# A token scan's chunk boundary: eight stores instead of 32, and outer products in four row tiles

### What does this kernel compute?

```python
def step(carry, tok):
    slots, St = carry
    q = tok @ sb_wq + sb_bq
    a = softmax(einsum('bd,bnd->bn', q, slots) / scale, -1)
    read = einsum('bn,bnd->bd', a, slots)
    slot_out = read @ sb_wo + sb_bo
    wr = tok @ sb_ww + sb_bw
    g = sigmoid(a)[..., None]
    slots = (1 - g) * slots + g * (a[..., None] * wr[:, None, :])
    ...
    for l in range(2):
        ...                       # gated update of St, layer norm of xh
    supd = ba[..., None] * xh[:, None, :] @ sup_w + sup_b
    g2 = sigmoid(ba)[..., None]
    slots = (1 - g2) * slots + g2 * supd
    out = slot_out + xh @ op_w + op_b
    return ((slots, St), out)
```

### What does the change do?

The reads of one group of four steps and one kind are stored by one transfer with four slots in its access pattern, where there was one transfer for each slot: 8 stores and the one of `kdelta` for a chunk, not 32 and that one. The outer products are formed from 32 rows at a time, the diagonal blocks alone: 32 products of 32 rows, 128 output partitions and 64 columns, in an order that goes round four row tiles and four banks, where there were 8 of 128 rows and 256 columns. A bank now holds eight neighbouring sequences, so the add into `base_T` is contiguous; all four banks are signalled at the last round.

```diff
                     for j in range(J):
                         for k in range(2):
-                            for i in range(CH // J):
-                                slot = 2 + 2 * i + 1 - k
-                                sp.dma_start(mem.kappa[k][bass.ds(c * CH + J * i + j, 1), :, bass.ds(c * CH, CH)].rearrange("s b t -> (s b) t"),
-                                             reads[B * j:B * j + B, slot, :]).then_inc(S["reads_stored"], 16)
+                            sp.dma_start(mem.kappa[k][bass.ds(c * CH, CH), :, bass.ds(c * CH, CH)].rearrange("(i j) b t -> j b i t", j=J)[j, :, :, :],
+                                         reads[B * j:B * j + B, 3 - k::2, :]).then_inc(S["reads_stored"], 16)
...
-                sp.wait_ge(S["reads_stored"], 16 * 33 * Z.CHUNKS + 1)
+                sp.wait_ge(S["reads_stored"], 16 * 9 * Z.CHUNKS + 1)
...
-                    for g in range(4):
-                        for q in range(2):
-                            mm = pe.matmul(outer[g][:, 256 * q:256 * q + 256], rows[:, 2 * g + q, :], coefs_T[:, 2 * g + q, :], start=True, stop=True)
-                        mm.then_inc(S["outer_done"], 1)
+                    for q in range(8):
+                        for g in range(4):
+                            mm = pe.matmul(outer[g][:, N * q:N * q + N], rows[32 * g:32 * g + 32, q, :], coefs_T[32 * g:32 * g + 32, q, N * g:N * g + N], start=True, stop=True)
+                            if q == 7:
+                                mm.then_inc(S["outer_done"], 1)
...
                         dve.wait_ge(S["outer_done"], c * 4 + g + 1)
-                        add(by4(base_T[:, :, :])[:, :, 2 * g:2 * g + 2, :], outer[g][:, :].rearrange("p (q g n) -> p g q n", q=2, g=4),
-                            by4(kept_T[:, :, :])[:, :, 2 * g:2 * g + 2, :]).then_inc(S["base_ready"], 1)
+                        add(base_T[:, 8 * g:8 * g + 8, :], outer[g][:, :].rearrange("p (q n) -> p q n", q=8), kept_T[:, 8 * g:8 * g + 8, :]).then_inc(S["base_ready"], 1)
...
-                            dve.wait_ge(S["reads_stored"], c * (16 * 33) + 1)
+                            dve.wait_ge(S["reads_stored"], c * (16 * 9) + 1)
```

### What does the profiler show before the change?

The page is one execution under the profiler, slowest core; times in us unless marked ns, Lnnn a source line. Parts: engine busy times, 40 slices in busy tenths (PEclk is TensorE's granted clock), DMA queues, the critical chain, the costliest instruction groups (busy, mean ns, idle before and its releaser), DMA issues. The chain is left out here.

```text
span 5741.9 us, 99590 instructions
## 1 busy us (share of the span) xinstructions
PE 3460.7 (60%) x30334; PEld 2547.7 (44%) x30335; DVE 3199.0 (56%) x12081; ACT 1487.8 (26%) x6136; POOL 537.8 (9%) x629
## 2 busy tenths in 40 slices
PE   6773104999234666757676666767576588208860
PEld 4442003776122554545454554545454456106640
DVE  3335422554453878868687878868685543621111
ACT  2221001333121323323232323323232254102210
POOL 0000471000661000000000000000000000040022
PEclk8886557999665555555555555555555587559985
DMA  5102113222321010010101010010101000014431
GB/s 162 45 0 75 40 49 90 77 78 81 105 88 39 17 31 18 19 30 17 32 17 32 17 31 19 19 30 17 32 17 55 32 1 0 1 37 121 134 104 30
DMA packets 357848, 264.06 MB, mean 46 GB/s; under 512 B 92452, under 2 KB 310741, under 8 KB 355349
## 3 DMA queue, kind: packets, MB, share of 16 engines
q1 hardware_dynamic: 341031, 225.31, 13.8%
q0 software_dynamic: 16384, 33.59, 2.0%
HBM read 161.64 MB, written 97.62 MB: 45 GB/s over the span
## 5 line engine op out<-in xcount | busy, mean ns | idle before, releaser
L1443 PE MATMUL banks<-scan_prod_e,scan_same_b 128*128 128x64 f32 x1728 | 402.1, 425 | 120.9 <-DVE scan_prod_e L1673 120.3
L1443 PEld LDWEIGHTS banks<-scan_prod_e,scan_same_b 128*128 128x128 f32 x1728 | 378.1, 330 | 170.2 <-DVE scan_prod_e L1673 170.2
L2062 POOL MEMSET mha_head<- 128x8 f32 x1 | 0.1, 104 | 2806.3 <-POOLq L80 2806.3
L1511 PEld LDWEIGHTS banks<-scan_w2K_T,scan_base_p 128*64 128x64 f32 x4096 | 229.1, 224 | 49.1 <-ACT scan_w2K_T L1627 36.8
L1511 PE MATMUL banks<-scan_w2K_T,scan_base_p 128*64 128x2 f32 x4096 | 240.0, 247 | 0.0
L2534 DVE COPY experts_y<-banks 128x256 f32<-128x256 f32 x64 | 27.2, 425 | 327.6 <-PE banks L2492 327.6
L842 PE MATMUL banks<-w_up,experts_xT 128*128 x576 | 209.1, 445 | 0.3 <-DVE experts_xT L881 0.3
L1462 PE MATMUL banks<-ident,scan_no 32*16 32x32 f32 x2048 | 77.6, 230 | 214.6 <-DVE scan_no L1803 214.0
L1656 ACT COPY scan_oT<-banks 128x32 f32<-128x32 f32 x256 | 47.5, 185 | 599.2 <-PE banks L1462 599.2
L642 POOL DMA_INDIRECT dispatched<-dispatch_stage,dispatch_put x192 | 197.3, 1028 | 57.4 <-issue 57.4
L2517 ACT ACTIVATE experts_hT<-banks,experts_b1T 128x256 f32<-128x256 f32 x256 | 107.4, 471 | 350.6 <-PE banks L2479 349.1
(11 more groups left out here) (634 smaller groups left out, 9420.6 us busy)
## 6 DMA issues: line engine op xcount, KB each, us to landing
scan_in_rep<-record SPq DMA_DIRECT2D x524, 64.2 KB, 1.9
experts_w<-in_L_ffn_w_dram SPq DMA_DIRECT2D x128, 256.0 KB, 2.9
experts_x<-dispatched SPq DMA_DIRECT2D x288, 64.0 KB, 1.8
results<-experts_y SPq DMA_DIRECT2D x288, 64.0 KB, 1.6
dispatched<-attn_zeros SPq DMA_DIRECT2D x1, 16384.0 KB, 59.9
record<-scan_in_rec SPq DMA_DIRECT2D x8, 1028.0 KB, 4.1
dispatched<-attn_zeros SPq DMA_DIRECT2D x1, 8192.0 KB, 88.1
scan_keep_all<-keep SPq DMA_DIRECT2D x8, 1024.0 KB, 6.6
```

Source lines behind the costliest of these rows:

```text
L1443: mm = pe.matmul(A_, same_b[:, :], prod_e[:, i, :], start=i == 0, stop=i == last - 1)
L1511: pe.matmul(XT_[half, 2 * p:2 * p + 2], base_p[:, p, :], w2K_T[:, 2 * p:2 * p + 2], start=False, stop=False)
```

### How fast was the old version?

| | |
|---|---|
| median of 3 runs | 5757.58 us (5735.37 to 5762.1) |
| profiled execution, its own time | 5743.58 us |
| span of the profiled execution | 5741.9 us |
| scan, from the first `kept_T` to the next stage's first load | 1802.9 to 4403.9 us |
| busy in that stretch of 2601.0 us | PE 1733.2, VectorE 2032.2, ScalarE 806.2 us |
| granted TensorE clock in that stretch | 0.52 |
| VectorE waits for the reloaded `l0` (before `prod_y`) | 61.0 us in 8 waits |
| VectorE waits for the loaded `keep_all` (before `kept_T`) | 36.0 us in 7 waits |
| VectorE waits for the outer products (before `base_T`) | 13.9 us in 11 waits |
| `kept_T` of the first inner boundary | starts at 2129.56, takes 2.29 us |
| each of the four adds into `base_T` | 0.69 us |

### What was predicted before the run?

It took the scan as a one-core chain bounded by what ends last at each chunk boundary, SyncE's l0 store; 7 x 5.5 + 8 x 1.3 + 8.5 = 57 us less gave 5701 us, range 5676 to 5736.

### Did it help?

Change in run time: -0.97%.

The changed kernel takes 5698.07 us (median of 5 runs, 5696.22 to 5705.83) against 5757.58 us (median of 5 runs, 5735.37 to 5765.77): ratio 0.9903, 95% interval 0.9881 to 0.9926. It is faster, by 43 to 69 us (5757.58 times 1 less the interval's ends).

The account below looks back on a forecast made before the run.

Parts of the forecast that it names:

- The forecast of the gain inside the scan: Scan chunk boundaries and scan end: 7 x 5.5 + 8 x 1.3 + 8.5 = 57 us less.
- one term: Seven inner boundaries: the l0 store follows its copy without waiting for SyncE, 5.5 us less in each.
- another: Outer products and adds into base_T: base ready 1.3 us earlier in each of eight chunks.
- SyncE is what the boundary waits for: Chunk boundary: 32 kappa stores occupy SyncE 18.42 us; l0_stage, ready at 2140.02, has its store issued only at 2145.58.
- eight stores free it well ahead: Chunk boundary: eight stores take about 5 us; SyncE is back at its wait near 2132, before l0_stage is ready.
- the earlier store of `l0` saves 5.5 us: Seven inner boundaries: the l0 store follows the copy once SyncE is free, 5.5 us less in each.
- 8.5 us at the end of the scan: Scan end: next stage's first load, issued at 4403.89 behind the last stores, comes about 8.5 us earlier.
- the products of the four row tiles (32 rows each) overlap: Outer products: 64 records take about 2 us if four row tiles overlap, which was expected.
- the 7.6 of one after another: Outer products, opposite case: 64 records at 0.118 us run serially, 7.6 us; 5735 us with cheap stores, 5782 with costly ones.
- the outer products gain 1.3 us in each chunk: Base update: kept_T and four adds of 0.69 us bound it; base_T ready near 2134.8 instead of 2136.16, eight chunks.

### Why the time came out where it was forecast, and which step was wrong

The main cause of the gain is that SyncE, the queue which issues the stores, is free before the next chunk's `l0` (the products of the rewritten base with the chunk's queries) is ready. In the kernel before, its 32 stores of the finished reads took 18.4 to 20.0 us at each of the seven inner boundaries, and the store of `l0`, which the whole chunk waits for, was issued 5.2 to 8.4 us after `l0` was ready, 46.1 us in all. With eight stores it is issued 0.03 us after, and the last boundary, where the next stage waited for the stores, is 8.7 us shorter. With the eight stores alone, and the old outer products, the scan fell from 2591.8 to 2534.5 us and the time to 0.991 of before (95% interval 0.988 to 0.9939). With the new outer products alone the time was 1.001 of before (0.9996 to 1.0024).

Point by point, against what the prediction said:

- It forecast 5701 us; measured were 5698.07. That these lie so near is luck. The forecast of the gain inside the scan was 57 us, and the trace shows 45.2 there: one term was 7.4 us too small and another had the wrong sign and was 22 us off. The medians differ by 14 us more than the scans, and the times by 10 us (after) to 30 us (before) from one execution to the next.
- That SyncE is what the boundary waits for, and that eight stores free it well ahead: right. The eight stores were put at about 5 us to issue, and 5.00 us were measured at the first inner boundary.
- That the earlier store of `l0` saves 5.5 us at each of seven inner boundaries, 38.5 in all: mis-sized. The size was read from one boundary, the first, which is one of the two least late; the seven average 6.6 us, and 45.9 us were won.
- 8.5 us at the end of the scan, where the next stage's first load stood behind the last stores: right, 8.7.
- That the products of the four row tiles (32 rows each) overlap: right, though less than hoped. The 64 records took 3.69 us, not 2, and not the 7.6 of one after another, which was priced from a row at the full clock (1.00), while these ran at 0.50. The weight loads show the overlap: they start in fours within 20 to 27 ns, then 140 to 194 ns pass to the next four; each lasts 328 ns (median), and 64 of them are done in 3.51 us, about six at a time, where the query products' loads over all 128 rows ran about two at a time (64 of 110 ns in 3.02 us before). The Trainium skill says the same ("TensorEngine Tiling (Array Packing)", Key Properties: different tiles can load weights and multiply in parallel).
- That the outer products gain 1.3 us in each chunk, 10 us in all: wrong, and this is the step that failed. Up to the rewritten base it nearly held at the first inner boundary, from which it was read: the base was ready 5.62 us after the start of the multiplication that keeps the old part, against 6.60 before, 0.98 us earlier. In five of the seven inner boundaries, though, the kernel before already took only 4.91 to 5.45 us there, and 4.9 us is what that multiplication and the four adds take with no wait between them. Counted from the first outer product, the base was ready only 3.3 us earlier in all eight chunks (50.8 us against 54.1). And the sum stopped there and took what follows as unchanged. The next work of TensorE, 64 records of products with the queries, entered at half clock instead of full and took 5.10 us instead of 3.18 at the first inner boundary. Over eight chunks these products grew from 25.4 to 40.6 us, and the stretch from the first outer product to the ready `l0` from 85.0 to 96.8 us: a loss of 11.8 us where a gain of 10 was forecast.

The clock's part was tested by adding work. With three products of 128 rows and 256 columns put in behind the new outer products, their result unused, the query products fell from 40.6 to 31.0 us in all; their eight stretches took 3.18 us at a granted clock of 1.00 to 5.14 us at 0.58. The scan became 8.3 us shorter, 6.6 of them between the first outer product and the ready `l0`. Whether the narrower products or the idle time behind them keep the clock from rising stays open, as the added products change both. The Trainium skill tells of a gate that sets TensorE's clock by how busy the engine has been of late ("TensorE: Matmul & The Clock Gate", Part 1: The HAM clock gate); the trace agrees: at the first inner boundary the query products ran at 1.00 behind 6.5 us of products over all 128 rows, and they began at 0.50 behind 3.7 us of narrow ones and 2.5 us of idleness.

The gain from the stores is one of a threshold, not a price for each store. With 16 stores, which took 11.27 us at the first inner boundary instead of 5.00, the scan lasted 2546.9 us, as long as with eight (2546.6).

What is left open: the medians differ by 59.5 us and the scans by 45.2. The interval of the ratio (43 to 69 us) holds the smaller number too, so the rest need not be an effect of the change. Thirteen later executions of the kernel before had a median of 5750.29 us, against which the changed kernel is 52 us faster. And what lies behind the scan, with the same instructions, took 1338.0 us before and 1348.5 after, and 1341.6 to 1356.9 us with 16 stores, with the eight stores alone and with the added products.

### What carries over to other kernels?

Where one queue issues stores that nobody waits for ahead of a transfer that everybody waits for, look at when it comes back to that wait, at every boundary and not at one: fewer, larger stores gain until it is back in time, and nothing beyond. When TensorE's work is made shorter, cost what it does next at the granted clock that the shorter work leaves behind. Here, at the first inner boundary, the outer products became 2.8 us shorter on TensorE and the query products behind them 1.9 us longer; as VectorE's adds stand between the two, the base was ready only 1.0 us earlier, and the stage lost. A term of a sum has to be followed to the wait that ends last, not to the end of the changed lines.

### What did the runs show that was not expected?

- More work on TensorE made the kernel's scan shorter: six more records of 128 rows and 256 columns in each chunk, 2.93 us of them, and 2538.3 us instead of 2546.6 (the whole time, of one execution, does not show it: 5707.8 us).
- Issuing is not small here beside the transfer. A store of 2 KB held SyncE for 18.42 / 32 = 0.58 us and landed 1.4 us after its issue (median), so 32 of them held the queue far longer than the median one was in flight. Of the 0.58 us the issuing instruction itself took 0.35 (median); the rest is register work between the issues. The Trainium skill calls the sequencer's time to start a transfer usually small relative to the transfer ("DMA: Bandwidth & Descriptors", Issuing engines are not separate DMA queues); for stores this small it was two fifths of it. A store of four times the size took 5.00 / 8 = 0.63 us to issue, hardly more.
- The old outer products took 5.1 to 6.5 us from chunk to chunk (granted clock 0.57 at the first inner boundary, and 1.00 right behind them, so it rose near their end); the narrow ones took 3.69 us at 0.50 in every one of the eight.
